# Order of TensorE's work within a step of a cross-attention kernel: transposes ahead of Q's part

**Profiler page.** One profiled execution on the slowest core, in us unless ns is written; L12 is line 12 of the kernel. 1 busy time (PEld: TensorE's weight loads), 2 busy tenths in 40 slices (PEclk: granted clock), 3 DMA queues, 4 the chain that ended last, 5 costly groups with the idle time before them and its releaser, 6 DMA issues.

```text
span 1112.9 us, 23936 instructions
## 1 busy us (share of the span) xinstructions
PE 1026.0 (92%) x7829; PEld 839.5 (75%) x7829; DVE 840.6 (76%) x2400; ACT 676.1 (61%) x1979; POOL 575.0 (52%) x1535
## 2 busy tenths in 40 slices
PE   6994587899999999999999999999999999999978
PEld 5872466778787878787887878787878787877856
DVE  3145277888888888888888888788878888887862
ACT  1134376766676666766766766676776676676630
POOL 0000255655565665656555656565656656655650
PEclk9798798999999999999999999999999999999989
DMA  9498556877869887968879778878698778877662
GB/s 292 137 210 184 133 112 143 150 161 148 184 130 194 177 166 137 195 136 155 164 159 194 150 161 163 179 138 185 128 199 164 174 146 177 144 143 139 136 115 81
DMA packets 465941, 177.63 MB, mean 160 GB/s; under 512 B 433417, under 2 KB 442917, under 8 KB 465817
## 3 DMA queue, kind: packets, MB, share of 16 engines
q1 hardware_dynamic: 465817, 176.10, 76.6%
HBM read 43.15 MB, written 28.05 MB: 64 GB/s over the span
## 4 chain that ended last, share of the span: by engine, by line
PE 72%; DVE 9%; DMA 4%; issue 2%; POOL 2%; ACT 1%; SPq 1%; DVEq 0%; POOLq 0%
PE ps_O L1003 27%; PE ps_Q L1037 21%; PE ps_U L1023 11%; PE ps_S L979 10%; DMA pts<-ph 3%; PE ps_M L1051 2%; DVE pr L917 1%; DVE n L929 1%; DVE f L933 1%; DVE x_in L866 1%; DVE attn L942 1%; PE ps_M L1065 1%; DVE f L949 1%; DMA x_in<-in_x_dram 1%; ACT pr L770 1%
## 5 line engine op out<-in xcount | busy, mean ns | idle before, releaser
L770 ACT ACTIVATE pr<-ps_S,bias 128x73 f32<-128x73 f32 x1280 | 288.7, 338 | 171.9 <-DVE bias L881 171.9
L847 POOL TENSOR_TENSOR ph<-pr,ph 128x440 f16<-128x440 f32 x320 | 228.2, 734 | 241.2 <-ACT ph L782 241.0
L1003 PE MATMUL ps_O<-wo_hi,aT 128*128 128x320 f16 x1280 | 295.5, 302 | 25.2 <-DVE x_in L866 25.2
L1037 PE MATMUL ps_Q<-xT,wq_hi 128*128 128x512 f32 x800 | 279.7, 415 | 6.2 <-DVE qT L854 6.1
L782 ACT ACTIVATE ph<-pr 128x584 f16<-128x584 f32 x320 | 204.2, 688 | 7.6 <-DMA pts<-ph 2.6
L1003 PE MATMUL ps_O<-wo_lo,aT 128*128 128x320 f16 x640 | 192.2, 300 | 0.0
L1003 PEld LDWEIGHTS ps_O<-wo_hi,aT 128*128 128x128 f16 x1280 | 125.4, 98 | 86.8 <-DVE x_in L866 29.5
L1023 PE MATMUL ps_U<-xm,pts 128*128 128x110 f16 (+1 forms) x2560 | 158.7, 214 | 17.3 <-DMA pts<-ph 16.9
L979 PE MATMUL ps_S<-kbd,qT 128*128 128x308 f32 x960 | 171.0, 314 | 1.1 <-ACT pr L770 1.0
L1037 PEld LDWEIGHTS ps_Q<-xT,wq_hi 128*128 128x128 f32 x800 | 145.9, 190 | 33.5 <-DVE qT L854 8.0
L874 DVE TENSOR_REDUCE smax<-ps_S 128x8 f32<-128x584 f32 x160 | 121.9, 762 | 62.0 <-PE ps_S L979 61.6
(11 more groups left out here) (163 smaller groups left out, 1380.1 us busy)
## 6 DMA issues: line engine op xcount, KB each, us to landing
x_in<-in_x_dram SPq DMA_DIRECT2D x16, 1280.0 KB, 6.7
out_dram<-x_in SPq DMA_DIRECT2D x64, 320.0 KB, 3.1
w_k<-in_L_xattn_W_k_dram SPq DMA_DIRECT2D x5, 512.0 KB, 9.1
w_ip<-in_L_xattn_W_k_ip_dram SPq DMA_DIRECT2D x1, 2560.0 KB, 11.9
w_v<-in_L_xattn_W_v_dram SPq DMA_DIRECT2D x1, 2560.0 KB, 19.8
w_ip<-in_L_xattn_W_v_ip_dram SPq DMA_DIRECT2D x1, 2560.0 KB, 10.3
pts<-ph SPq DMA_TRANSPOSE x160, 4.4
xm<-x_d SPq DMA_DIRECT2D x20, 110.0 KB
```

What stands on the lines that cost most here:

```text
L770: last = nc.scalar.activation(pr[p % P_RING][:, j, h, :], sc[:, j, h, 0:T], ACT.Exp, bias=bias[p % 2][:, j, h:h + 1], scale=SCALE)
L847: nc.gpsimd.tensor_tensor(lo, full[:, :, t0:t1], one[:, :, 0, t0:t1], ALU.subtract).then_inc(pl_ready, 1)
L1003: last = nc.tensor.matmul(o_bank[half % 2][:, 0:HALF], stationary, moving, start=(k, a, b_) == O_MMS[0], stop=(k, a, b_) == O_MMS[-1])
L1037: last = nc.tensor.matmul(ps_Q[:], wq[a][:, c, k * P:(k + 1) * P], xT[(CC * i + c) % XT_RING][b_][:], start=(c, a, b_) == Q_MMS[0], stop=( ...
```

**Starting point.**

| what | value |
| --- | --- |
| median of 3 runs | 1114.44 us (1108.41 to 1116.14) |
| the profiled execution: its time, its span | 1114.77 us, 1112.9 us |
| TensorE matmul (PE) busy | 1026.0 us, 92% |
| TensorE weight load (PEld) busy | 839.5 us, 75% |
| VectorE (DVE) busy | 840.6 us, 76% |
| ScalarE (ACT) busy | 676.1 us, 61% |
| GpSimd (POOL) busy | 575.0 us, 52% |
| mean granted TensorE clock | 0.974 |

**Task.**

```python
q = heads(hidden_states @ W_q)
k_t = heads(text_ehs @ W_k)
v_t = heads(text_ehs @ W_v)
probs_t = jax.nn.softmax(jnp.einsum('bhsd,bhtd->bhst', q, k_t) * attn_scale, axis=-1)
text_out = jnp.einsum('bhst,bhtd->bhsd', probs_t, v_t)
...
attn_scores = jnp.einsum('bhsd,bhnd->bhsn', q, k_ip) * attn_scale
qsem = _l2norm(jnp.einsum('bhst,bte->bhse', probs_t, text_ehs))
sem = jnp.einsum('bhse,bne->bhsn', qsem, ip_n)
probs_ip = jax.nn.softmax(attn_scores + SEM_SCALE * sem, axis=-1) * spatial_mask[None, None, :, None]
ip_out = jnp.einsum('bhsn,bhnd->bhsd', probs_ip, v_ip)
...
out = (text_out + ip_out) @ W_out + b_out + residual
```

**Patch.** Within TensorE's step, the loop over the transposes of x and the transposes of the second attention stand ahead of Q's part. The instructions and their waits are the same ones, and the other engines' programs are unchanged.

```diff
                     last.then_inc(u_ready, 1)
 
+                for j, c in x_at(p):
+
+                    if c == 0:
+                        pe.wait_ge(x_loaded[j % X_RING], 16 * (j // X_RING + 1))
+                    if j:
+                        if m_free is not None:
+                            pe.wait_ge(*m_free)
+                        m_free = xT_lo, CC * j + c + 1
+                    for q in range(SUB):
+                        last = nc.tensor.transpose(x_bank(j, c)[:, q * P:(q + 1) * P],
+                                                   x_in[j % X_RING][:, q, c * P:(c + 1) * P], ident[:])
+                    last.then_inc(xT_ready, 1)
+
+                i = ip_at(p)
+                if i is not None:
+
+                    pe.wait_ge(pip_ready, CC * (i + 1))
+                    if i == 0:
+                        pe.wait_ge(cleared, 3)
+                    if m_free is not None:
+                        pe.wait_ge(*m_free)
+                    m_free = pT_lo, i + 1
+                    for q in range(SUB):
+                        last = nc.tensor.transpose(ps_M[0:IPR + 1, q * P:(q + 1) * P], pip[:, q, :], ident[:])
+                    last.then_inc(pT_ready, 1)
+
                 if q_at(p) is not None:
...
                     if part == 1:
                         last.then_inc(q_ready, 1)
 
-                for j, c in x_at(p):
...
-                i = ip_at(p)
...
```

More of the change, by code:

```diff
@@ L1025, in _ @@
                     last.then_inc(u_ready, 1)
[L1027 to L1040, removed]
                 for j, c in x_at(p):
@@ L1066, in _ @@
                     last.then_inc(pT_ready, 1)
+                if q_at(p) is not None:
+                    m, part = q_at(p)
+                    i, k = divmod(m, CC)
+                    mms = Q_PARTS[part]
+                    if part == 0 and m:
+                        pe.wait_ge(q_lo, m)
+                    for c, a, b_ in mms:
+                        if k == 0 and (a, b_) == PASSES[0]:
+                            pe.wait_ge(xT_lo, CC * i + c + 1)
+                        last = nc.tensor.matmul(ps_Q[:], wq[a][:, c, k * P:(k + 1) * P], xT[(CC * i + c) % XT_RING][b_][:],
+                                                start=(c, a, b_) == Q_MMS[0], stop=(c, a, b_) == Q_MMS[-1])
+                    if part == 1:
+                        last.then_inc(q_ready, 1)
 _INS = ["x", "ctx_2048", "fside_S_0", "L0_xattn_W_q", "L0_xattn_W_k", "L0_xattn_W_v", "L0_xattn_W_k_ip",
```

**Estimate beforehand.** The prediction took TensorE to bound the main loop: new waits of about 0.7 us a tile over 15 tiles add 10 us, less 2 us given back, giving 1122 us, with a range of 1111 to 1131 us.

**Outcome.** Slower: a run takes 1.1% more time than it did.

The changed kernel took 1125.64 us (median, 1124.94 to 1129.2) against 1114.49 us (1108.41 to 1116.14) for the kernel before in the same comparison. The ratio is 1.0114, with a 95% interval of 1.0094 to 1.0134: slower by 11.2 us. The profiled execution took 1125.6 us, its span is 1123.8 us (1112.9 before).

What follows compares the result with a forecast made beforehand.

Steps and rivals of the forecast that it cites:

- about 0.7 us a tile: TensorE's waits for VectorE to free the transposes' bank, summed over a tile; over 15 tiles, 10 us.
- Its likeliest case: Whole kernel: time within 1% of before, 57%; slower by over 1% had 38%, faster by over 1% had 5%.
- The two waits that were priced: Transposes waiting for VectorE's subtraction: 0.3 us in step 2, 0.4 us in step 6, including about 0.07 us for the signal.
- the four other groups of transposes: Transposes in the other four steps that have them: either slack or tight within 0.1 us.
- VectorE catching up: TensorE's delay leaves VectorE time before the next step; part of the estimated 2 us taken off.
- scores behind a long matmul: Scores behind a long Q matmul can hide their weight load; part of the estimated 2 us taken off.
- TensorE's stalls for VectorE's output addition: Main loop, 300 to 900 us: ten equal stalls, 14.8 us; a new wait not taken out of them adds time.

**Why the prediction was right, and which of its steps missed.**

In this section the ten steps of a tile are numbered 0 to 9. x is transposed in steps 0, 1, 2, 6 and 7, and the second attention in step 5. Averages are over 12 tiles of one profiled execution of a kernel, and "waited" is what the transposes start later than 0.81 us behind the start of the attention values, where they start when nothing holds them.

**The main cause.** The transposes overwrite one PSUM bank that VectorE must have read. Behind Q, that wait was covered by Q's seven or eight matmuls; ahead of Q, TensorE, which the whole main loop hangs on, stands still for it. It shows with one group moved: with only the transposes of step 6 moved (the step behind the second attention's transposes), the kernel took 1121.44 us against 1113.19, about 8 us where all six groups cost 11.2, and that step grew by 0.47 us a tile. With the transposes of all six groups put behind Q's first three matmuls instead, so that nothing waits and scores still follow Q, the time was 1114.17 us against 1113.19, a ratio of 1.0007 (0.9986 to 1.0028).

**The direction and the size.** The forecast was 1122 us in a range of 1111 to 1131; 1125.64 was measured. It saw the waits as about 0.7 us a tile; the tile grew by 0.73 us. Its likeliest case, at 57%, was a change within 1%, and the measured one is 1.14%. That the two numbers agree is partly luck. The changed kernel waited 1.37 us a tile, twice what was forecast, and 0.54 us of it was given back in step 8; the forecast had neither the extra wait in step 7 (0.65 us) nor the return for it.

**The two waits that were priced.** The forecast took, for each of the two steps, the end of VectorE's subtraction and the time at which the transposes could start. Step 6 (behind the second attention's transposes), priced at 0.4 us, waited 0.46 us. Step 2, priced at 0.3 us, waited 0.18 us: step 1 had grown by 0.15 us, so the scores of step 2 came later, and VectorE's bias started 2.71 us behind them instead of 2.90. Part of the lag was thus already paid. The delay between the end of the subtraction and the start of the transposes, put at about 0.07 us, is 0.05 us in one tile's step 6 of the changed kernel (521.11 to 521.16).

**The step that missed.** The forecast said that the four other groups of transposes have slack or are tight within 0.1 us. It holds for steps 0, 1 and 5 (0, 0.08 and 0 us), not for step 7. Its transposes waited 0.65 us, the longest wait of all. The forecast read VectorE's time in step 7 from the kernel before, where in the tile that it read the subtraction ended 0.16 us ahead of the transposes' earliest start (522.39 and 522.55). But the delay in step 6 changes which of two engines comes first in step 7: VectorE's bias (a `tensor_scalar` of 128x8) now starts behind the start of a subtraction of GpSimd and lasts 0.96 us instead of 0.20, in 14 of 16 tiles. The two subtractions behind it, and the bank's release, come 0.6 us later, counted from the step's scores. With step 7's transposes moved alone, step 6 isn't late, the bias stays short, and the kernel took 1112.26 us against 1114.24, no loss. The kernel before had a sign of it: in its step 3 the bias lasted 1.1 us or more in 12 of 16 tiles, each time just behind the start of the same subtraction of GpSimd.

The Trainium skill states this kind of contention in "SBUF — State Buffer", section "Who interferes with whom": a `tensor_scalar` of VectorE can run in a mode that uses the ports it shares with GpSimd, and whichever instruction is first holds them to its end. By that rule, the trace agrees: in the changed kernel the bias ends 0.03 us behind GpSimd's instruction (526.32 and 526.29), and in the kernel before it is short where it starts first (580.26, GpSimd at 580.40). The subtraction of Q, which reads PSUM and one SBUF tensor, took 0.68 us with GpSimd's instruction running beside it (580.38, before) and 0.68 us nearly without (526.23, after). That the ports are the cause was not tested by itself; what the runs show is the order of starts and the durations.

**What was given back.** The forecast took 2 us off, for VectorE catching up and for scores behind a long matmul. The second is in the trace: the output product starts 0.85 us behind the scores instead of 0.93 us in four steps behind moved transposes (steps 2, 3, 6 and 7), 0.33 us a tile; step 1 stayed at 0.93. But the moved groups cost about as much on the other side: without any wait, with the transposes of steps 0 and 5 alone ahead of Q, the time from the values to the next scores grew by 0.02 and 0.05 us, and where all six groups stood behind three matmuls of Q by 0.04 to 0.09 us each. So this term is near zero net. VectorE's catching up is what made step 2's wait shorter than priced. The large give-back was one that the forecast left at zero; it named TensorE's stalls for VectorE's output addition (14.8 us in ten tiles before) as the place where a new wait would be free, and booked no wait there. In step 8 the output product waits for VectorE's addition in either kernel, and with a wait of 0.65 us in step 7 that stall is 0.54 us shorter (10.3 us in ten tiles). With steps 6 and 7 moved together the kernel took 1121.02 us, no more than with step 6 alone (1121.44).

**The rest.** The tile grew by 0.73 us in the changed kernel and by 0.55 us with only the transposes of steps 6 and 7 ahead of Q. The 0.18 us between them lie in steps 1, 2 and 3 of the changed kernel (0.15, 0.15 and -0.11 us). Steps 1 and 2 were not moved by themselves, so that their waits cause it is argued and not shown.

**What to carry to other kernels.**

Before moving work ahead on the engine that sets the time, compare, step by step, when the engine that releases it ends with when the moved work could start: work that stood between covered the wait, and one step of ten made 0.47 us longer was about 8 us of 1113 here, while transposes behind three of Q's matmuls cost nothing that the time shows. Here a wait in the step ahead of a stall for another engine was paid from that stall, and one elsewhere went into the time, so price each wait with the next stall behind it. A delay also changes which of two engines comes first further on, so a release time read from the kernel before holds only up to the first step that the change makes late.

**What the runs showed of the hardware that was not expected.**

A VectorE instruction of 128x8 fp32 that takes 0.20 us took 0.96 us when it started 0.23 us behind the start of a GpSimd subtraction of 128x512 that lasts 1.16 us, and ended 0.03 us behind it. In the traces of the seven kernels 136 of these instructions start within such a subtraction with over 0.1 us of it left, and every one ends 0.03 us behind it. The other way round, started 0.14 us ahead of it, it took its 0.20 us. On the average of 12 tiles this instruction starts, in step 7, 0.13 us ahead of GpSimd's subtraction in the kernel before and 0.23 us behind it in the changed one. A shift of 0.36 us between two engines let VectorE free the bank 0.6 us later, counted from the step's scores (3.38 us before, 3.99 after).

The wait of a group of fp32 transposes is seen best on the weight loads: in 600 us of the changed kernel their rows gave 12.3 us of waiting for the bank where the matmuls' rows gave 7.6 us. The average starts of the transposes give 1.37 us a tile, 13.7 us in ten tiles.
